# PV issued for one step at a time between scores, from the last maximum unit on, in a gated cross-attention and mixture-of-experts layer

### Which function is being tuned?

```python
# xattn: 16 heads of 8 dims, q/k/v and qc/kc/vc are projections split by heads
att  = einsum('bhqd,bhkd->bhqk', q, k) * scale          # own keys, 256, causal
y    = einsum('bhqk,bhkd->bhqd', softmax(where(causal, att, -inf)), v)
attc = einsum('bhqd,bhkd->bhqk', qc, kc) * scale        # context keys, 1601
y    = (y + einsum('bhqk,bhkd->bhqd', softmax(attc), vc)) @ Wp + bp
x    = x + tanh(g_xattn) * y
# ffn: router picks 2 of 8 experts, out = sum_e we * (silu(x @ w1[e] + b1[e]) @ w2[e] + b2[e])
x    = x + tanh(g_ffn) * ffn(layernorm(x))
```

### What does the change do?

`STEPWISE_FROM` is the phase behind the last one that has a maximum unit; with these sizes it is 26. From that phase on PV of step 2p is issued after the four scores of step 2p+1, ahead of the scores of step 2p+2; PV of step 2p+1 stays at the end of the phase. This concerns phases 26 to 31, steps 52 to 63. What is computed and the number of instructions of each kind stay the same.

```diff
+    STEPWISE_FROM = max(phase for phase in range(PHASES) if any(UNITS_OF[phase])) + 1
...
                     scores(2 * p + 1 + j // GROUP, j % GROUP)
+                    if p >= STEPWISE_FROM and j == GROUP - 1:
+                        pv(2 * p)
                 for n, u in UNITS_OF[p][SLOTS]:
                     unit(n, u)
                 if p in ROUTER_PHASES:
                     up(0, ROUTER_PHASES.index(p))
-                if p > 0:
+                if 0 < p < STEPWISE_FROM:
                     pv(2 * p)
                 pv(2 * p + 1)
```

### Where does the old version spend its time?

How to read it: one execution, slowest core, us unless ns; L and a number is a source line. 1 busy time by engine, 2 the same in 40 slices (tenths; PEclk the granted TensorE clock), 3 DMA queues, 4 the chain that set the end, 5 groups by cost and what they waited for, 6 DMA issues and landing times.

```text
span 290.6 us, 5368 instructions; the slowest of 8 cores (288.3 to 290.6 us)
## 1 busy us (share of the span) xinstructions
PE 275.1 (95%) x1983; PEld 184.4 (63%) x1983; DVE 213.4 (73%) x570; ACT 185.1 (64%) x366; POOL 118.5 (41%) x129
## 2 busy tenths in 40 slices
PE   8979969999999999999999999999999879999993
PEld 2475946566756766766666666675455479888872
DVE  6369987998987988888887998895010174746995
ACT  1345305466855875777576666685888648988870
POOL 5296940641930950680780492140330160002451
PEclk9999989999999999999999999999999999999999
DMA  5176849203005104303300600200220000053001
GB/s 126 46 151 134 202 94 182 82 1 111 1 2 148 60 0 119 90 0 96 116 2 19 189 2 1 81 2 2 82 72 2 0 2 0 2 142 150 1 2 36
DMA packets 8693, 18.56 MB, mean 64 GB/s; under 512 B 1743, under 2 KB 4528, under 8 KB 8666
## 3 DMA queue, kind: packets, MB, share of 16 engines
q1 hardware_dynamic: 8666, 18.21, 24.1%
HBM read 11.07 MB, written 2.18 MB: 46 GB/s over the span
## 4 chain that ended last, share of the span: by engine, by line
PE 78%; DVE 16%; issue 2%; ACT 2%; POOL 0%; DVEq 0%; ACTq 0%; POOLq 0%
PE ps_s L507 20%; PE ps_y L586 16%; PE ps_a L553 10%; DVE max_x L1058 9%; PE ps_m L553 4%; PE ps_m L758 3%; PE ps_a L691 2%; PE ps_a L692 2%; PE ps_a L695 2%; DVE kx L1135 2%; PE ps_s L724 2%; PE ps_a L559 1%; PE ps_s L722 1%; PE ps_s L721 1%; PE ps_s L651 1%
## 5 line engine op out<-in xcount | busy, mean ns | idle before, releaser
L1058 DVE TENSOR_REDUCE max_x<-ps_a 128x1 f32<-128x400 f32 (+1 forms) x188 | 98.3, 567 | 11.7 <-PE ps_a L553 11.2
L894 ACT ACTIVATE probs<-ps_s 128x512 f32<-128x512 f32 x154 | 81.3, 617 | 28.0 <-PE ps_s L507 27.7
L507 PE MATMUL ps_s<-q,kx 128*128 128x512 f32 x223 | 93.6, 430 | 0.2
L553 PE MATMUL ps_a<-kx,q 128*128 128x400 f32 (+1 forms) x188 | 67.7, 377 | 3.0 <-DMA kx<-k_parts 1.7
L507 PEld LDWEIGHTS ps_s<-q,kx 128*128 128x128 f32 x223 | 41.4, 188 | 26.2 <-ACT probs L894 12.2
L1368 POOL TENSOR_SCALAR q<-q_rows,head_mask 128x512 fp32r<-128x512 f32 (+1 forms) x32 | 47.0, 1485 | 17.7 <-DMA q_rows<-q_parts 17.7
L553 PEld LDWEIGHTS ps_a<-kx,q 128*128 128x128 f32 x188 | 36.0, 192 | 13.0 <-DVE max_s L1062 4.3
L894 ACT ACTIVATE k_parts<-ps_s 128x512 f32<-128x512 f32 x69 | 36.7, 621 | 11.2 <-PE ps_s L507 11.1
L1058 DVE TENSOR_REDUCE max_x<-ps_m 128x1 f32<-128x400 f32 (+1 forms) x68 | 38.6, 568 | 6.4 <-PE ps_m L553 6.4
L1379 POOL TENSOR_SCALAR_AFFINE_SELECT probs<-probs 128x512 f32<-128x512 f32 x11 | 7.0, 637 | 73.6 <-ACT probs L894 73.6
L586 PE MATMUL ps_y<-probs,v 128*9 128x256 f32 (+1 forms) x576 | 36.9, 380 | 0.0
(11 more groups left out here) (199 smaller groups left out, 424.8 us busy)
## 6 DMA issues: line engine op xcount, KB each, us to landing
ctx_in<-in_ffn_w SPq DMA_DIRECT2D x8, 512.0 KB, 4.3
kx<-k_rows SPq DMA_DIRECT2D x12, 232.1 KB, 3.0
kx<-k_parts SPq DMA_DIRECT2D x9, 232.1 KB, 4.6
k_rows<-probs SPq DMA_DIRECT2D x3, 512.0 KB, 7.1
q_rows<-q_parts SPq DMA_DIRECT2D x21, 64.0 KB, 2.8
q<-gate_rows SPq DMA_DIRECT2D x2, 512.0 KB, 6.2
probs<-gate_rows SPq DMA_DIRECT2D x2, 512.0 KB, 7.9
ctx_in<-in_ctx_t SPq DMA_DIRECT2D x2, 406.5 KB
```

Of the source, the lines that this page charges most:

```text
L507: pe.matmul(out, chunk, rows, start=True, stop=True).then_inc(scores_ready, 1)
L553: mm = pe.matmul(out[:, 0:width], q_n[:, i, CROSS, qt * P:(qt + 1) * P], kx[:, g, k0:k0 + width], start=True, stop=True)
L894: act.activation(out, score_banks[score_bank(number)].rearrange("p (i n) -> p i n", n=width), ACT.Exp, scale=SCALE).then_inc(exp_done, 1)
L1058: nc.vector.tensor_reduce(out, src, AX_X, ALU.max).then_inc(unit_reduced, 1)
```

### How long did it take before?

| | us |
|---|---|
| time, median of 3 runs | 293.45 (292.75 to 294.19) |
| the profiled execution's own time | 292.27 |
| its span, slowest core | 290.6 (288.3 to 290.6 over the cores) |
| PE busy | 275.1 (95%) |
| VectorE (DVE) busy | 213.4 (73%) |
| ScalarE (ACT) busy | 185.1 (64%) |
| GpSimd (POOL) busy | 118.5 (41%) |

### What happened to the run time?

Run time stayed within half a per cent, down by 0.45%.

| | before | after |
|---|---|---|
| time, median, us | 293.57 (16 runs) | 292.14 (16 runs) |
| ratio, 95% interval | | 0.9955 (0.9942 to 0.9969) |
| profiled execution's own time / span | 292.27 / 290.6 | 291.85 / 290.1 |
| PE busy in the span | 275.1 | 274.8 |
| ScalarE busy in the span | 185.1 | 185.5 |

What follows compares the result with a forecast made beforehand. PE was taken to wait for banks at ScalarE's pace, then leave ScalarE idle during PV. Gains of 0.0 + 0.25 + 0.8 + 0.8, about 1.85 us, gave 291.6 us, range 290.5 to 293.2.

Steps and rivals of the forecast that it cites:

- Phases 29 and 30, forecast 0.8 us less each: Phases at 215.79 and 221.15 us: two stepwise steps 4.2 us plus 0.36 us router work, 4.55 us instead of 5.36.
- the 1.16 that their durations add up to: PE's scores of one step: a first score of 0.44 us and three at about 0.24 us.
- half a PV pair: PV of one step with its start on PE, about 0.95 us; four exponentials of 1.9 us fit behind the PV.
- The new wait for the mask: PV of step 54 waits for its mask, ending at 208.12 us; 0.75 us of new wait eats the two earlier phases' gain.
- Phase 28, forecast 0.25 us less: Phase right after the group boundary: PV's wait for the copy of y leaves a gain of 0.2 to 0.3 us.
- a wait of 0.4 us for ScalarE's copy of y: Right after 210.73 us, PV of the new group waits about 0.4 us for ScalarE's copy of y.
- the outcome within 0.5%: Whole kernel time: chance 0.29 of a change within 0.5%, against 0.63 faster by more and 0.08 slower.
- a chain that shifts as a whole: What follows the changed phases was taken to move as one, so their gain of about 1.85 us carries through.
- The last mask stays hidden: At the end of attention, the last mask hides behind the last score, exponential and table load (1.28 us).
- The strongest way to the other side: Doubled score/PV switches cost what overlap gains, leaving new waits of 0.75 and 0.4 us: 294.6 us; slower given 0.08.
- the forecast's 0.44 us for a first score: First score of each step on PE, taken as 0.44 us, against about 0.24 us for the next three.

### Why the forecast of a faster kernel was right, and the gain smaller than its sum

**The main cause.** The kernel became 1.3 us faster by the ratio (0.9955, 0.9942 to 0.9969; medians 293.57 and 292.14 us) because in phases 29 and 30 PE no longer waits for exponentials. In the paired order it issues eight scores in a row into four banks, so that the last four follow ScalarE, one in 0.49 us, while the two PV steps behind them leave ScalarE idle. Stepwise, 16 PV matmuls (0.98 us) stand between four scores and the next four, and each score finds its bank free: the phase takes 4.56 us instead of 5.36, and 4.56 instead of 5.35. That is 1.59 us, of which phases 26 to 28 take back 0.28. (PV of phase 25 to the turn of the last y is the stretch spoken of below: the last place before the changed order that both kernels have, to the transposes behind the last PV.) With the order changed in phases 29 and 30 alone, the stretch from PV of phase 25 to the turn of the last y fell from 28.99 to 27.45 us (ratio of the times 0.9931, 0.9915 to 0.9948). With the exponentials of these phases taken of half the queries only, and the other probabilities left stale, the paired order took 4.48 us for phase 29 and the stepwise one still 4.56: without the pace of ScalarE there is nothing to gain, and the stepwise order costs a little.

**Phases 29 and 30, forecast 0.8 us less each.** Measured 0.80 and 0.79. The terms held too: four scores 1.12 us for the 1.16 that their durations add up to, half a PV pair 0.98 us for 0.95.

**The new wait for the mask, forecast 0.75 us.** Measured 0.81 us on PE. The forecast said that it eats what the phases up to there gain, 0.0; measured 0.11 us more than before. PE's order makes it so: the four scores of the next group's first step (step 56) stand behind the PV that waits. The Trainium skill, "PSUM — Partial Sum Buffer", section "Engine vs sequencer instructions", says that matmuls start and complete in program order; the trace agrees, since none of these scores starts before 208.91 us in the chain, though the last of the exponentials that free their banks ends at 207.74 us.

**Phase 28, forecast 0.25 us less: the term that was mis-sized.** It took 5.23 us instead of 5.06, 0.17 us more. The forecast held against this phase only a wait of 0.4 us for ScalarE's copy of y. What it left out is that the wait for the mask starves ScalarE as well: it idles 1.69 us with the next scores held back and starts their four exponentials only at 209.43 us, so that two of them have yet to start when phase 28 begins at 210.36 us. PE's scores there find their banks taken, and two of the first four come after 0.49 us instead of 0.23. The wait for the copy itself never showed on PE: the copy ends at 211.98 us, and the last of these scores at 212.05. With phase 27 alone left in the old order, scores of step 56 ahead of the PV that needs the mask, phase 28 took 4.62 us, 0.61 less, and phases 26 and 27 7.17 us instead of 8.03: the stepwise order in phase 27, with its wait of 0.81 us, cost 1.46 us in all. That kernel took 289.57 us, ratio to before 0.9895 (0.9854 to 0.9935).

**The sum.** Forecast 0.0 + 0.25 + 0.8 + 0.8 = 1.85 us, measured in the stretch -0.11 - 0.17 + 0.80 + 0.79 = 1.31. The 0.54 us between them are 0.42 from phase 28 and 0.11 from the boundary ahead of it. The forecast time, 291.6 us, stood 0.5 us under the median of 292.14. The gain of 0.45%, with an interval of 0.31 to 0.58, lies just inside the outcome within 0.5% that was given 0.29, and not in the one above it that was given 0.63. The forecast also took what follows for a chain that shifts as a whole. In the profiled executions it did not quite: from the turn of the last y to the end the eight cores took 61.2 us in the mean before and 61.5 after.

**The last mask stays hidden: it did.** From the end of phase 30 to the turn of the last y it takes 3.46 us, 3.45 before, although PV of step 62 now waits 0.46 us for its mask: the end goes over the last score, its exponential and the table load of 1.28 us.

**The strongest way to the other side, doubled switches that eat the gain (294.6 us).** They are real but small. The first score behind PV takes about 0.43 us (0.66 for two) against 0.23 for the ones behind it, so a switch costs about 0.2 us, one more in each phase. With the halved exponentials, where nothing else was to be gained, the stepwise phases 29 and 30 were 0.08 and 0.06 us longer than the paired ones. The Trainium skill, "TensorEngine Tiling (Array Packing)", section "Key Properties", says that a change of tiling mode drains the engine; PV works in four column groups and the scores on the whole array, and the trace agrees, with 0.2 us at that change, though no run here separates a drain from other causes. That cost was in the forecast's 0.44 us for a first score.

### What carries over to other kernels?

Count the banks between a producer and its consumer, and put the producer's other work where the banks run full, not behind the whole burst: here 16 matmuls between two bursts of four took a phase from 5.36 to 4.56 us. But where such work itself waits for a third engine (a mask, a copy), leave the scores that feed the second engine ahead of it; a wait on the engine at the head of the chain is paid once there and again as a backlog behind it (0.81 us of wait; 1.46 us came back when the order of that phase was). Then look at each stage by itself. The stepwise order gains 1.6 us in the two phases that no mask or copy touches (29 and 30). It gains 1.2 us in the two beside the phase with the masks (26 and 28), if that phase (27) keeps the old order; with phase 27 stepwise too, those 1.2 us are lost and 0.24 us more. In the last phase (31) it changes nothing.

### What was not expected of the hardware?

- Exponentials of 128 x 512 take 0.61 us each in the trace, but back to back one starts every 0.48 us (the steps of 0.49 us in PE's scores are that pace); halved to 128 x 256 they take 0.39 us and let a score through every 0.28 us. The interval between starts, and not the duration of one, is what belongs into a sum. The Trainium skill, "ScalarE: Activation LUTs", section "What ACT_TABLE_LOAD costs", has neighbours overlap by about 93 ns; here it is 0.13 us, and the measurement decides.
- Behind the attention, from the turn of the last y to the end, the cores of one run differ by more than the change brings. In the kernel after, core 1 needs 287.3 - 226.44 = 60.9 us from the turn of the last y to the end, and core 3 289.6 - 227.18 = 62.4 us. The windows of the two (us, busy time of PE, PE's weight loads, VectorE, ScalarE and GpSimd, granted clock, DMA) show both cores partly at the lower level of 1.2 GHz instead of the full 2.4 GHz, but at different times: core 1 only behind 262 us (0.91), core 3 mainly before it (0.89), where PE is busy 31.2 of 32 us:

```profile
core 1: us, PE busy (x) PEld busy (x) DVE busy (x) ACT busy (x) POOL busy (x), PEclk, DMA share, GB/s
230.00:262.00 32.00, 30.46 (x177) 26.32 (x176) 20.18 (x61) 25.55 (x52) 4.84 (x5) 1.00 0.20 67
262.00:290.00 28.00, 20.47 (x91) 15.96 (x89) 19.64 (x25) 15.08 (x26) 10.15 (x6) 0.91 0.04 10
...
core 3: us, PE busy (x) PEld busy (x) DVE busy (x) ACT busy (x) POOL busy (x), PEclk, DMA share, GB/s
230.00:262.00 32.00, 31.20 (x171) 27.55 (x170) 18.51 (x58) 24.46 (x50) 4.83 (x5) 0.89 0.18 49
262.00:290.00 28.00, 23.03 (x102) 18.05 (x101) 21.69 (x28) 17.34 (x30) 10.14 (x6) 0.98 0.09 31
```

  The part behind the attention also differs between kernels that have the same code there. In the mean of the eight cores of one profiled execution it took 61.2 us before, 61.5 after, 61.4 with only phases 29 and 30 stepwise and 60.7 with only phase 27 kept in the old order. The mean clock granted to all cores over all runs on record goes the same way: 0.990 (7 runs), 0.986 (16), 0.986 (4) and 0.992 (4). No run here tells what brings the clock down, or whether the order of PV has a hand in it, so this stays open. It may be part of why attention and whole time don't agree more closely: 1.54 us less in the attention and 2.0 us by the ratio with only phases 29 and 30 stepwise, 2.76 and 3.1 us with only phase 27 kept.
